# A decoder layer on one core: broadcast rows of B four steps ahead and of C two, parts of q and k written and read back two steps apart

### What is the reference?

```python
q, k, v = bitlinear(x, w_q), bitlinear(x, w_k), bitlinear(x, w_v)      # 16 heads of 32
attn = softmax(where(causal, q @ k.T / sqrt(32), -1e30)) @ v
...
def step(state, xs):                      # 512 positions, 512 channels x 16 states
    d_t, B_t, C_t, u_t = xs
    dA = jnp.exp(d_t[..., None] * A)
    state = state * dA + (d_t * u_t)[..., None] * B_t[:, None, :]
    y_t = jnp.einsum('ben,bn->be', state, C_t)
```

### What was edited?

SyncE's order of issue changes: at step n the load of B for step n+4 comes first, once step n's product has been made, and the load of C for step n+2 follows, once hC of step n-2 has been made. (Before, both were for step n+3, and the load of C waited for hC of step n-1.) q's parts are written at step 5 and read back at step 7, k's at steps 9 and 11 (before: 3 and 4, 6 and 7). k is projected in step 6 rather than 5, and in TensorE's order both projections stand behind the scores of their step.

```diff
-DT_STEP, Q_STEP, K_STEP = 0, 2, 5
+DT_STEP, Q_STEP, K_STEP = 0, 2, 6
+PARTS_OUT = {5: 0, 9: 1}
+PARTS_IN = {7: 0, 11: 1}
...
-AHEAD = 3
+AHEAD, C_AHEAD = 3, 2
...
                     for n in range(AHEAD):
                         load_B(n, 0)
+                    for n in range(C_AHEAD):
                         load_C(n, 0)
...
+            load_B(AHEAD, 0)
+
-            def load_turn(it, steps):
-                for n in steps:
-                    k = n + AHEAD
-                    b = (it + k // NST) // NG
-                    wait_dBu(sp, it, k - NBB)
-                    load_B(k % NST, b)
-                    sp.wait_ge(hC_done, it * NST + k + 1)
-                    load_C(k % NST, b)
-                    if n == Q_STEP + 1:
+            def load_turn(it, last):
+                for n in range(NST):
+                    if not (last and n + NBB >= NST):
+                        wait_dBu(sp, it, n)
+                        load_B((n + NBB) % NST, (it + (n + NBB) // NST) // NG)
+                    if not (last and n + C_AHEAD >= NST):
+                        sp.wait_ge(hC_done, it * NST + n + C_AHEAD + 1)
+                        load_C((n + C_AHEAD) % NST, (it + (n + C_AHEAD) // NST) // NG)
+
+                    if PARTS_OUT.get(n) == 0:
                         sp.wait_ge(q_lo, it + 2)
                         sp.wait_ge(d_q, it * 64 + 64)
                         parts_out(q_parts, parts)
-                    if len(steps) < NST:
+                    if last:
                         continue
-                    if n == Q_STEP + 2:
+                    if PARTS_IN.get(n) == 0:
                         sp.wait_ge(d_parts, it * 32 + 48)
                         apart(sp, sp_steps)
                         stack(q_st[:, (it + 1) % 2], Q_PARTS, q_parts, d_q)
-                    if n == K_STEP + 1:
+                    if PARTS_OUT.get(n) == 1:
                         sp.wait_ge(k_lo, it + 2)
                         sp.wait_ge(d_k, it * 64 + 64)
                         parts_out(k_parts, parts)
-                    if n == K_STEP + 2:
+                    if PARTS_IN.get(n) == 1:
                         sp.wait_ge(d_parts, it * 32 + 64)
                         apart(sp, sp_steps)
                         stack(k_st[:, (it + 1) % 2], K_PARTS, k_parts, d_k)
...
+                    for m in MAX_STEP[n]:
+                        scores(m)
                     if n == Q_STEP:
                         pe.wait_ge(dt_abs, it + 2)
                         pe.wait_ge(dt_relu, it + 2)
                         project_qk(0, ps_misc[:], (it + 1) % TURNS, q_ps)
                     if n == K_STEP:
                         pe.wait_ge(q_ev, it + 2)
                         project_qk(1, ps_misc[:], (it + 1) % TURNS, k_ps)
-                    for m in MAX_STEP[n]:
-                        scores(m)
```

More of the change, by code:

```diff
@@ L459, in _ @@
             with sp.Fori(0, TURNS - 1) as it:
-                load_turn(it, range(NST))
-            load_turn(TURNS - 1, range(NST - AHEAD))
+                load_turn(it, False)
+            load_turn(TURNS - 1, True)
             sp.wait_ge(d_parts, TURNS * 32 + 16)
```

### What does the profiler show before the change?

One profiled execution on the slowest core, in us unless ns is written; L12 is line 12 of the kernel. 1 busy time (PEld: TensorE's weight loads), 2 busy tenths in 40 slices (PEclk: granted clock), 3 DMA queues, 4 the chain that ended last, 5 costly groups with the idle time before them and its releaser, 6 DMA issues.

```text
span 1594.5 us, 25887 instructions
## 1 busy us (share of the span) xinstructions
PE 1101.0 (69%) x6256; PEld 788.3 (49%) x6257; DVE 929.6 (58%) x1589; ACT 641.0 (40%) x1131; POOL 682.0 (43%) x561
## 2 busy tenths in 40 slices
PE   3674967767867868768768767766654029999990
PEld 1232745646645746546646645645434016666650
DVE  5986465475566465564665566575775743433435
ACT  4564444335444334444444444433434642222210
POOL 0006565665666554664664665662000641111110
PEclk8677577667667576677667678667666559999995
DMA  9807977777999966899888889876434232222228
GB/s 348 254 3 147 164 165 146 171 163 158 177 177 160 172 152 143 173 174 152 175 179 155 173 175 160 177 135 191 153 117 135 112 133 79 79 85 86 79 66 322
DMA packets 139781, 245.79 MB, mean 154 GB/s; under 512 B 15552, under 2 KB 40640, under 8 KB 139760
## 3 DMA queue, kind: packets, MB, share of 16 engines
q1 hardware_dynamic: 131776, 222.72, 63.1%
q0 software_dynamic: 5680, 18.65, 3.2%
q10 hardware_dynamic: 2304, 4.20, 0.7%
HBM read 203.49 MB, written 42.02 MB: 154 GB/s over the span
## 4 chain that ended last, share of the span: by engine, by line
PE 33%; issue 21%; DVE 16%; DMA 10%; POOL 10%; ACT 5%; SPq 2%; DVEq 1%; ACTq 1%; POOLq 0%
DMA Bs<-bc_rows 7%; POOL hC L561 6%; PE bank L1044 5%; DVE h L1365 5%; PE bank L1207 5%; PE bank L1189 4%; PE bank L1190 4%; PE bank L999 3%; PE bank L978 2%; DMA k_parts<-parts 1%; DVE mx L1384 1%; DMA o_r<-pair_y 1%; PE bank L1177 1%; ACT vf L758 1%; PE bank L934 1%
## 5 line engine op out<-in xcount | busy, mean ns | idle before, releaser
L561 POOL TENSOR_TENSOR hC<-h,Cs 128x512 f32<-128x512 f32 x256 | 326.6, 1285 | 152.4 <-DVE h L1365 140.6
L748 ACT ACTIVATE bank<-delta,negA 128x512 f32 x256 | 176.8, 691 | 343.2 <-DVE h L1365 343.0
L1365 DVE TENSOR_TENSOR_SCAN h<-bank,dBu 128x512 f32<-128x512 f32 x256 | 306.2, 1211 | 0.0
L1044 PEld LDWEIGHTS bank<-vf,pT 128*128 128x128 f32 x1280 | 245.0, 269 | 67.0 <-ACT pT L790 31.9
L1044 PE MATMUL bank<-vf,pT 128*128 128x33 f32 x1280 | 246.2, 335 | 39.6 <-ACT pT L790 38.8
L554 POOL TENSOR_TENSOR dBu<-du,Bs 128x512 f32<-128x512 f32 x128 | 162.4, 1269 | 232.4 <-DMA Bs<-bc_rows 226.0
L999 PE MATMUL bank<-identF,hC 128*128 128x128 f32 x1024 | 213.3, 349 | 0.9 <-POOL hC L561 0.9
L1348 DVE TENSOR_TENSOR dBu<-bank,Bs 128x512 f32<-128x512 f32 x128 | 88.0, 687 | 196.5 <-DMA Bs<-bc_rows 188.4
L790 ACT ACTIVATE pT<-bank,cqk 128x512 f32<-128x512 f32 (+3 forms) x256 | 130.4, 523 | 163.3 <-PE bank L1034 124.4
L999 PEld LDWEIGHTS bank<-identF,hC 128*128 128x128 f32 x1024 | 166.4, 199 | 11.2 <-issue 7.5
L1017 PE MATMUL bank<-k_st,q_st 128*128 x256 | 84.2, 361 | 87.0 <-DVE mx L1384 45.1
(11 more groups left out here) (226 smaller groups left out, 1819.4 us busy)
## 6 DMA issues: line engine op xcount, KB each, us to landing
Bs<-bc_rows SPq DMA_DIRECT2D x256, 256.0 KB, 6.8
Cs<-bc_rows SPq DMA_DIRECT2D x256, 256.0 KB, 6.1
slots_x<-zeros SPq DMA_DIRECT2D x1, 10023.0 KB, 38.0
e_x<-slots_x SPq DMA_DIRECT2D x39, 257.0 KB, 3.2
q_st<-q_parts SPq DMA_DIRECT2D x64, 128.0 KB, 4.4
k_st<-k_parts SPq DMA_DIRECT2D x64, 128.0 KB, 2.9
o_r<-pair_y SPq DMA_DIRECT2D x16, 512.0 KB, 10.2
wg<-in_wg_t SPq DMA_DIRECT2D x8, 704.0 KB, 9.4
```

The lines of the kernel that those rows point to most:

```text
L561: nc.gpsimd.tensor_tensor(hC[:, n % NHC], h[:, n % NH], Cs[n % NCC][:], ALU.mult).then_inc(hC_done, 1)
L748: nc.scalar.activation(ps_dA[(n + 2) % NDA][:], delta[:, nx % 2], ACT.Exp, scale=negA[:, nx % NG, (n + 2) % NST:(n + 2) % NST + 1]).then_i ...
L1044: last = mm(ps_o[hh % 2][:, qt * (HD + 1):(qt + 1) * (HD + 1)], pT[:, i % NPT, (qt - kt) * P:(qt - kt + 1) * P], vf[:, kt, hh], start=kt = ...
L1365: v.tensor_tensor_scan(h[:, n % NH], ps_dA[n % NDA][:], dBu[:, n % NDB], 0.0, ALU.mult, ALU.add).then_inc(scan_done, 1)
```

### What were the times without the change?

| | before |
|---|---|
| median of 3 | 1606.54 us (1605.64 to 1610.56) |
| profiled execution: time, span | 1596.38 us, 1594.5 us |
| TensorE matmul, VectorE, ScalarE, GpSimd busy | 69%, 58%, 40%, 43% |
| chain that ended last, by engine | PE 33%, issue 21%, DVE 16%, DMA 10%, POOL 10%, ACT 5% |
| DMA | 245.79 MB, mean 154 GB/s |
| Bs<-bc_rows, Cs<-bc_rows | 256 issues each, 256 KB, median 6.8 and 6.1 us to landing |

### What was predicted before the run?

The prediction took VectorE's stall for B's row to lie on each turn's path: 7.13 us saved, 2 us allowed against it, net 5.1 us in 15 turns, 77 us. It forecast 1530 us, between 1488 and 1572.

### Faster or slower?

The edit saved 4.1% of the run time.

The kernel takes 1542.09 us (median of 4, 1526.24 to 1543.78) against 1606.09 us for the kernel before beside it: a ratio of 0.9585, with a 95% interval of 0.9511 to 0.9658. On a second chip, in six runs, the ratio was 0.9677 (0.9633 to 0.9722). Ratios are estimated from single executions, leaving out those in the slow state (over 1.5% above the fastest of their kernel), so they are not quite quotients of medians.

The account below looks back on a forecast made before the run.

Parts of the forecast that it names:

- the wait for k's write: In each turn of the loop, SyncE was to stand 5.92 us for this write before issuing B's row for step 9.
- the 7.13 us: VectorE's idle time before step 9's product in the turn shown, taken to lie on the path and to go entirely.
- B's row for step 9: Load issued at 592.60 after k's read-backs, taking 5.30 us; after the change it leaves once step 5's product is done.
- The first long run of value products starts only behind it: TensorE's first long run was to start at 601.30, behind the stall, so removing the stall brings the turn's end forward.
- The allowance: 2 us a turn, estimated, against the gain: ScalarE's copy of k needs q's write landed; k's projection comes right before the maxima.
- 5.1 us a turn: Net gain forecast for each of the 15 turns that write k, 77 us in all.
- the range: The kernel's forecast time, 1530 us, was to lie between 1488 and 1572 us.
- The rival: q's write holds ScalarE's next decay and C comes late: 8 us a turn lost, about 1620 us; slower given 0.08.

### Why the prediction came out right in time and wrong in its cause

The main cause of the measured 64 us is that SyncE, which issues all transfers in order, no longer stands at the wait for something else in front of the load that is needed next. B's load came behind the wait for the buffer of C (free once GpSimd has made the hC of the step before); issued first and four steps ahead, it lands in time, and VectorE's waits for B fall from 171.2 us (between 190 and 1040 us of the span) to nothing that the trace lists. The new order of the loads alone gave 1.7% (1565.41 us, a ratio of 0.983 to the kernel before, 0.9754 to 0.9907). Once it is there, the later steps of q's and k's parts give another 1.7% (0.9677 with them, 0.9845 without, on one chip), and GpSimd's waits for C are 34.9 us with them and 116.0 without. Without it they gave nothing (1.0006, 0.9963 to 1.005).

**The cause.** The prediction put the whole gain down to the wait for k's write, at which SyncE was to stand for 5.92 us ahead of B's row: "no wait on k's write stands ahead of it, so the 7.13 us go". This step failed. The 5.92 us are the write's own time. SyncE issued other loads meanwhile, and by the waits of that turn stood only 1.1 us for the write (3.4 at most over the loop). Its issues in that turn of the kernel before (start us, us):

```profile
584.57 0.33 SPq L416 DMA_DIRECT2D k_parts<-parts  x1
585.15 0.33 SPq L396 DMA_DIRECT2D Bs<-bc_rows  x1
588.98 0.33 SPq L399 DMA_DIRECT2D Cs<-bc_rows  x1
590.64 1.77 SPq L421 DMA_DIRECT2D k_st<-k_parts  x4
592.60 0.37 SPq L396 DMA_DIRECT2D Bs<-bc_rows  x1
```

Ahead of the load at 588.98 it stood some 3.5 us for C's buffer, and the four read-backs took 1.8 us to issue. Over the loop (190 to 1040 us) it waited 395.5 us for hC and 31.3 us for k's write. With the parts moved and the loads left as they were, the wait for k's write was gone, the wait for hC grew to 501.8 us, and the kernel took 1590.89 us, 1.0006 of before: in one turn the products that had waited 7.13, 3.53 and 1.99 us for B waited 3.63, 1.87 and 5.15. In the changed kernel the wait for k's write is still there, 37.6 us; B's rows have left before it. The prediction read one turn's chain, and not SyncE's own waits.

**The row.** It spoke of B's row for step 9, released by step 5's product. VectorE makes the product of step n+1 ahead of scan n, and counted from the turn's first scan the product with the 7.13 us is that of step 11, whose row may leave once step 7's product is made. That was so at 582.83, 9.8 us before the row left.

**What lies behind the stall.** "The first long run of value products starts only behind it" was wrong too. TensorE started such a run of 8 matmuls already at 591.23, 4.8 us after the maxima's split, and was busy nearly throughout the stall. From the kernel before, the timeline of TensorE, and the window of the stall (us; busy us of TensorE, its weight loads, VectorE, ScalarE and GpSimd; granted clock, DMA share, GB/s):

```profile
591.23 1.92 PE L1044 MATMUL bank<-vf,pT 128*128 128x33 f32 x8 [0.18 <-ACT pT L790]
```

```profile
590.80:597.90 7.10, 6.92 (x34) 6.26 (x34) 0.00 (x0) 2.29 (x5) 5.74 (x5) 0.50 0.91 174
```

So nearly all of this 7.13 us was covered by TensorE's own work. Call the stretch from the maxima's split to the copy of y the attention half of a turn: it lost 3.0 us a turn (34.0 to 31.0), not 7.13. After the change TensorE is busy for 90% of it, and it takes 27.9 to 35.0 us, more at a lower granted clock; cutting the loads of C to an eighth left lengths of 27.9 and 31.5 us, with fewer of the longer. TensorE's clock is not its only limit: with filler matmuls added, three turns ran at a mean clock of 0.90 to 0.94 and their attention halves still took 29.1 to 30.8 us.

**The allowance.** 2 us a turn were set against the gain for ScalarE's wait for q's write and for k's later projection. ScalarE did wait, but 10.0 us in all between 190 and 1040 us, and the rest of the turn got 0.6 us shorter. Two mis-sized terms, 7.13 for 3.0 and -2 for +0.6, made up for each other in part: 5.1 us a turn were forecast, 3.6 came (57.1 us over 16 turns). That the time fell inside the range is luck as far as the mechanism goes.

**The rival.** The slower case was that ScalarE is held by q's write and C comes late. C did come late where the parts stayed at early steps, one step apart (116.0 us of waits for it), but the kernel was faster than before even so (0.9845). The likely reason, which no run tested, is that TensorE takes up hC three steps behind.

**A term that nobody had: the clock.** Of the 47.3 us that the attention halves lost, 36.3 are shorter busy time of the same matmuls (484.4 to 448.1 us) and 11.0 are less idle time. One link to the stalls shows in a turn before: VectorE waits 3.35 us for B up to 246.31, TensorE is idle nearly throughout the second of these windows, and in the third the clock has fallen (columns as above; 2 us between are left out):

```profile
243.30:247.30 4.00, 4.00 (x38) 3.55 (x37) 0.99 (x2) 1.35 (x3) 2.97 (x3) 1.00 0.83 185
247.30:249.30 2.00, 0.08 (x1) 0.00 (x0) 1.78 (x4) 0.96 (x2) 0.00 (x0) 1.00 0.94 139
...
251.30:257.30 6.00, 6.00 (x33) 5.88 (x34) 0.00 (x0) 1.33 (x3) 2.35 (x3) 0.50 0.86 145
```

1.00 is 2.4 GHz and 0.50 is 1.2 GHz; the run of 8 value products takes 1.9 us at the lower level and 1.07 at the upper. That the stalls cost time mostly by way of the clock is likely from this and not shown: how much of the 36.3 us their removal gave back in this way was not isolated. With 14 filler matmuls in TensorE's earlier gap the clock stayed up through it in the turn looked at and fell a few us later, and the kernel's time stayed (0.967).

### What carries over to other kernels?

Where one engine issues all loads in order, sum up its own waits over the loop before blaming a long transfer in a chain: the transfer's time is not the time that the issuing engine stood, taking away one wait only shows the next, and a load is early only if it stands ahead of every wait that is not its own. Read what the engine behind a stall does during it; if it has work, the stall is worth only the part that it leaves idle. And when loads are put ahead of the waits, transfers whose data is made late should move behind the step that makes it, or they hold up whatever has become the next load in line.

### What did the runs show of the hardware?

The split of the maxima is two VectorE operations on 128 x 16 elements. Each takes 0.17 us when GpSimd is idle (at 585.98 us of the trace before), and up to 1.2 us when a GpSimd operation has just begun. After the change, in the turn shown (VectorE, then GpSimd; start us, us):

```profile
554.96 1.22 DVE L1394 CAST mhl<-mx 128x16 bf16<-128x16 f32 x1
556.21 1.19 DVE L1395 TENSOR_TENSOR mhl<-mx,mhl 128x16 bf16<-128x16 f32 x1
```

```profile
554.88 1.26 POOL L560 TENSOR_TENSOR dBu<-du,Bs 128x512 f32<-128x512 f32 x1 [0.22 <-POOL sp_ab L543]
556.10 1.26 POOL L567 TENSOR_TENSOR hC<-h,Cs 128x512 f32<-128x512 f32 x1
```

Each ends just after the GpSimd operation that was running when it came. This fits the Trainium skill, "SBUF — State Buffer", section "SBUF: two separate sides": a VectorE operation with two SBUF inputs, or in a two-port mode, and a GpSimd operation that reads SBUF exclude each other for the whole instruction. The second operation has two SBUF inputs; whether the first runs in a two-port mode, no row shows. The pair lies on the way to the attention half, whose first transposition waits for it. Over 16 turns it took 19.3 us before, 29.2 after and 35.8 with the order of the loads alone, 9.9 and 16.5 us more, where nothing in the change touches either operation. That this time was lost from the gain was read from the traces and not tested by a run.
